# Quantised attention: the extra pieces of VectorE one step later, and more score rounding on ScalarE

### What does this kernel compute?

```python
def quantize(x, width=8, frac=4):
    q = jnp.clip(jnp.round(x * 16.0), -128, 127) / 16.0
    return x + jax.lax.stop_gradient(q - x)
...
xq = quantize(x)                                   # H = 16 heads of 8 columns
q = jnp.einsum('bnc,oc->bno', xq, quantize(Wq))    # k and v alike
attn = jnp.einsum('bhnd,bhmd->bhnm', quantize(q), quantize(k))
attn = jax.nn.softmax(quantize(attn * sm_scale), axis=-1)
attn = quantize(attn)
z = jnp.einsum('bhnm,bhmd->bhnd', quantize(attn), quantize(v))
out = jnp.einsum('bnc,oc->bno', quantize(z), quantize(Wproj)) + bproj
```

### Which lines change?

VectorE serves the pieces of stage D one step later than before, behind the next step's own work, and the stage gets one step more for that. The units that ScalarE rounds are no longer every third one: to those are added the steps in which VectorE serves a piece, 1 to 3 steps for each by a table. That makes 57 of 128 units instead of 43; the 14 new ones are 34, 37, 40, 79, 80, 95, 100, 103, 104, 116, 118, 119, 122 and 124. The other engines keep their pieces at the old steps.

```diff
-ACT_ROUNDS = 3
...
+VECTOR_STEPS = {"Q": 1, "K": 1, "V": 1, "P": 3, "scores": 2, "probs": 2, "out": 3, "gate": 3, "rank0": 1, "rank1": 1,
+                "rank2": 1, "gate2": 3}
+ACT_ROUNDS = sorted(set(range(0, 2 * UNITS, 3)) |
+                    {i + 1 + k for i, ps in PIECES["D"].items() for p in ps for k in range(VECTOR_STEPS.get(p[2], 0))
+                     if i + 1 + k < 2 * UNITS})
+ACT_ROUNDS_TO = [sum(a <= i for a in ACT_ROUNDS) for i in range(2 * UNITS)]
...
-STEPS = {"A": 4 * SLOTS * PAIRS + 19, "B": SLOTS * PAIRS + 6, "C": SLOTS * MT0 + 6, "D": 2 * UNITS + 13,
+STEPS = {"A": 4 * SLOTS * PAIRS + 19, "B": SLOTS * PAIRS + 6, "C": SLOTS * MT0 + 6, "D": 2 * UNITS + 14,
          "E": 0, "F": SLOTS * E1 * FT1 + 9}
...
         def rounded(rs, j):
 
-            by_act = j // ACT_ROUNDS + 1
-            return (rs["d_yv"], j + 1 - by_act) if j % ACT_ROUNDS else (rs["d_ya"], by_act)
+            by_act = ACT_ROUNDS_TO[j]
+            return (rs["d_ya"], by_act) if j in ACT_ROUNDS else (rs["d_yv"], j + 1 - by_act)
...
                     for i in range(STEPS["D"]):
-                        if i < 2 * UNITS and i % ACT_ROUNDS == 0:
+                        if i in ACT_ROUNDS:
                             act.wait_ge(rs["d_s"], i + 1)
...
-                        if i < 2 * UNITS and i % ACT_ROUNDS:
+                        if i < 2 * UNITS and i not in ACT_ROUNDS:
                             dve.wait_ge(rs["d_s"], i + 1)
...
-                        pieces("D", i)
+                        if i:
+                            pieces("D", i - 1)
```

### Where does the old version spend its time?

The page is one execution under the profiler, slowest core; times in us unless marked ns, Lnnn a source line. Parts: engine busy times, 40 slices in busy tenths (PEclk is TensorE's granted clock), DMA queues, the critical chain, the costliest instruction groups (busy, mean ns, idle before and its releaser), DMA issues.

```text
span 1462.0 us, 22285 instructions
## 1 busy us (share of the span) xinstructions
PE 1264.2 (86%) x6827; PEld 768.7 (53%) x6827; DVE 1000.8 (68%) x2587; ACT 781.1 (53%) x1537; POOL 620.7 (42%) x1007
## 2 busy tenths in 40 slices
PE   8999999997776677999889999999977665789998
PEld 3444566543434355777634445665434343557775
DVE  6666543556886768888765765445578867688887
ACT  1554344326776555666525643443367764566664
POOL 4224201115786444565622232011177863545554
PEclk9999999999998799999998999999989987999999
DMA  7000000000000011111100000000000000111111
GB/s 258 1 1 1 1 1 0 1 1 1 1 2 2 15 52 50 43 45 44 46 29 0 2 1 1 1 1 1 0 1 2 1 1 15 58 44 44 44 46 42
DMA packets 18152, 32.93 MB, mean 23 GB/s; under 512 B 1726, under 2 KB 6386, under 8 KB 17906
## 3 DMA queue, kind: packets, MB, share of 16 engines
q1 hardware_dynamic: 18034, 31.51, 6.7%
HBM read 30.45 MB, written 1.05 MB: 22 GB/s over the span
## 4 chain that ended last, share of the span: by engine, by line
PE 60%; DVE 13%; POOL 12%; issue 11%; ACT 4%; POOLq 0%; DVEq 0%; ACTq 0%
POOL shared_acf L1647 7%; PE low_banks L803 4%; PE low_banks L930 3%; PE low_banks L932 3%; PE low_banks L931 3%; PE bank L777 3%; PE low_banks L854 2%; PE bank L764 2%; PE bank L863 2%; PE bank L623 2%; PE low_banks L850 2%; PE low_banks L920 2%; PE low_banks L918 2%; PE low_banks L919 2%; PE low_banks L790 2%
## 5 line engine op out<-in xcount | busy, mean ns | idle before, releaser
L1647 POOL TENSOR_SCALAR shared_acf<-shared_acf,drin 128x512 bf16<-128x512 f32 x256 | 182.7, 714 | 84.7 <-DVE drin L1495 66.4
L1128 ACT ACTIVATE shared_acf<-shared_bd 128x512 f32<-128x512 int8 x256 | 160.4, 627 | 94.1 <-POOL shared_acf L1647 87.7
L886 PE MATMUL low_banks<-cb,shared_acf 128*128 128x128 bf16 x1024 | 109.8, 237 | 93.8 <-DVE shared_bd L1487 52.6
L886 PEld LDWEIGHTS low_banks<-cb,shared_acf 128*128 128x128 bf16 x1024 | 76.5, 106 | 165.4 <-POOL shared_acf L1647 87.6
L1681 POOL TENSOR_SCALAR hidden_r<-hid_extra 128x512 fp32r<-128x512 f32 x128 | 112.9, 882 | 98.1 <-ACT hid_extra L1142 56.5
L1417 DVE CUSTOM_DVE_ANT_0 low_banks<-low_banks,cb 128x128 f32<-128x128 f32 (+3 forms) x256 | 118.8, 519 | 24.3 <-PE low_banks L724 24.1
L930 PE MATMUL low_banks<-hidden_r,weights_r 128*128 128x512 f32 x256 | 105.0, 410 | 34.3 <-DVE hidden_r L1520 18.5
L1681 POOL TENSOR_SCALAR hidden_r<-shared_bd 128x512 fp32r<-128x512 f32 x128 | 95.6, 747 | 91.2 <-ACT shared_bd L1142 84.1
L1487 DVE COPY shared_bd<-low_banks 128x512 bf16<-128x512 bf16 x256 | 105.8, 416 | 30.2 <-PE low_banks L886 28.6
L1520 DVE TENSOR_TENSOR hidden_r<-hid_extra,hidden_r 128x512 fp32r<-128x512 f32 x128 | 97.6, 772 | 36.2 <-POOL hidden_r L1681 36.1
L1520 DVE TENSOR_TENSOR hidden_r<-shared_bd,hidden_r 128x512 fp32r<-128x512 f32 x128 | 89.6, 700 | 23.4 <-POOL hidden_r L1681 23.3
(11 more groups left out here) (266 smaller groups left out, 3291.7 us busy)
## 6 DMA issues: line engine op xcount, KB each, us to landing
w1F<-in_f_w SPq DMA_DIRECT2D x40, 256.0 KB, 2.5
w2F<-in_f_w SPq DMA_DIRECT2D x40, 256.0 KB, 2.6
X<-in_x SPq DMA_DIRECT2D x4, 256.0 KB, 3.2
wBk<-in_b_wk SPq DMA_DIRECT2D x1, 1024.0 KB, 9.8
out<-shared_acf SPq DMA_DIRECT2D x4, 256.0 KB, 3.1
cf<-in_const_f SPq DMA_DIRECT2D x1, 968.0 KB, 13.1
cb<-in_const_b SPq DMA_DIRECT2D x1, 864.0 KB, 14.6
small<-in_w_small SPq DMA_DIRECT2D x1, 709.0 KB
```

What stands on the lines that cost most here:

```text
L886: last = tr(bf_bank(2 + j % 2)[:, k * P:k * P + P], Pb[:, j % 4, k * P:k * P + P], ident_b)
L1128: av(Ed[:, j % 4, :], y8[:, j % 4, :], ACT.Exp, scale=1.0 / GRID, accum_out=dsum[:, j % 4:j % 4 + 1]).then_inc(rs["d_exp"], 1)
L1647: g.tensor_scalar(Pb[:, j % 4, :], Ed[:, j % 4, :], drin[:, j % 4:j % 4 + 1], 8.0, ALU.mult, ALU.add).then_inc(rs["d_p4"], 1)
```

### How long did it take before?

| what | before |
|---|---|
| time, median of 3 runs | 1458.74 us (1457.75 to 1462.71) |
| profiled execution, its own time | 1463.76 us |
| span of the profiled execution | 1462.0 us |
| PE busy | 1264.2 us (86%) |
| DVE busy | 1000.8 us (68%) |
| ACT busy | 781.1 us (53%) |
| POOL busy | 620.7 us (42%) |

### What was predicted before the run?

GpSimd sets the pace where attention flows, VectorE only around its extra pieces. Gate 3.4 us, 1 to 2 us of wait and 1.7 us elsewhere: some 6, about 4 us per stage, 8 of 1458.7; 1451 us, 1442 to 1460.

### Faster or slower?

Change in run time: -1.6%.

The kernel after takes 1438.67 us (median of 4 runs, 1434.45 to 1441.89) against 1458.78 us before in the same comparison (1457.75 to 1462.71): 20.1 us less. The ratio is 0.9842, with a 95% interval of 0.9818 to 0.9866, which is 19.5 to 26.5 us.

A forecast was written before the change was run, and what follows sets the result against it.

The forecast's parts named there:

- the roundings: Stage D: 14 roundings per stage leave VectorE, 9.5 us; 3.4 us counted around the gate, 1.7 us around projection and cross attention.
- the delay: Pieces of stage D: one more step, about 1 us, to become ready; counted as 1 to 2 us of the gate's wait.
- five added roundings around the projection and the cross attention: Stage D, projection and cross attention: half of five roundings counted as gain, 1.7 us, less what ScalarE then costs.
- Around the queries, keys and values GpSimd is already full, and nothing comes back.: Steps 33 to 40, next slot's queries, keys and values: GpSimd has no idle time left, so no gain there.
- VectorE matters by its reciprocal: Around VectorE's extra pieces: GpSimd idles 40.4 us ahead of its probabilities in 160 us, 31.6 us released by VectorE's reciprocal.
- Part of it is caught up again later.: Stage D: of some 6 us at most gained per stage, about 4 us remain after later catching up.
- The other side: ScalarE late by 0.3 us for each added rounding.: Runs of consecutive ScalarE roundings: late exponentials, 0.3 us or more for each of 14, about 1466 us; slower given 0.14.

### Why was the prediction wrong?

The direction was right: faster. The size was not: 1451 us was forecast, with 1442 to 1460 as the range, and the kernel took 1438.67 us. 8 us were expected, 20.1 came. Both terms of its sum, the roundings and the delay, did gain something, so the direction was not luck; the one held to be larger came out smaller, and the other several times as large.

**The main cause.** VectorE works in order, and in the old order a late or long piece stood ahead of the next unit's copy, reciprocal and rounding, on which the other engines wait. Moving the pieces behind those three, with VectorE's and ScalarE's work left as it was, shortened the two attention stages from 331.45 to 313.72 us, with VectorE busy 250.47 and 250.68 us, and the kernel by 14.0 us (1461.62 to 1447.62). Giving ScalarE the 14 extra roundings per stage with the pieces left where they were shortened the stages by 5.3 us and the kernel by 6.1 us (1461.62 to 1455.53). Within the noise the two add up to the 20.1 us that the whole change gained. The Trainium skill says in "PSUM — Partial Sum Buffer", section "Engine vs sequencer instructions", that the queues of ScalarE, VectorE and GpSimd are strictly first in, first out; the trace of the kernel before agrees, with a bank of turned probabilities that was full at 1091.68 us and copied out at 1093.94 us, right behind a piece.

**The step that failed: what the extra step of a piece is worth.** The prediction priced the delay at 1 to 2 us of one wait, the one ahead of the gate, and took the rest of its 4 us per stage from roundings that VectorE no longer does. That a piece gets time to become ready was right; the size was not. With the delay alone the two stages became 17.7 us shorter (14.0 us timed), that is 7 to 9 us per stage; with the roundings alone 5.3 us (6.1 us timed), some 3 us per stage. (The sum also counts five added roundings around the projection and the cross attention; there are six, which makes 0.3 us.) Six pieces waited in each stage, not eight, for 10.0 and 10.7 us together, and the delay alone brought these waits from 20.7 to 3.8 us.

Becoming ready is not the whole of it, and this was missing from the prediction. With each piece put behind the next step's copy and reciprocal, but ahead of its rounding, the waits stayed at 19.6 us and the stages were still 12.3 us shorter: what counts there is what VectorE had handed out before it stood in the wait. In the full change the waits are 18.0 us, hardly less than before, and the stages 24.7 us shorter.

**"Around the queries, keys and values GpSimd is already full, and nothing comes back."** This stretch, with the quantised x ahead of it, gave 6.5 us over the two rounds (72.6 to 66.1 us for the units 16 to 48), nearly as much as the gate with 7.4 us (75.2 to 67.8 us). The reading was taken from the wrong place: the window with 11 probabilities in 10 us, at 1125 to 1135 us, lies behind the pieces, which VectorE serves at 1102 to 1111 us in that round. The same view of the kernel before, placed there, has 7 probabilities and GpSimd busy with them for 4.35 of 10 us (window, length, busy time, PE clock, DMA, GB/s):

```profile
1102.00:1112.00 10.00, 4.35 (x7) 1.00 0.01 2
```

The gain there is the delay's: with it alone the stretch took 65.7 us, and the added roundings took nothing more off (66.1 us). A window must be placed by the instruction that it is meant to judge.

**VectorE matters by its reciprocal.** The prediction read GpSimd's idle time, 31.6 us of it per stage ended by the reciprocal, as its link to VectorE. With only the reciprocal of the next step put ahead of each piece the kernel was not faster (1470.28 beside 1466.08 us, ratio 1.0014, interval 0.9989 to 1.0039) and the stages took 331.29 us: 3.3 us gained around the output of the cross attention E were lost elsewhere. With only the copy of turned probabilities put ahead it took 1455.06 us beside 1466.08, and the stages 321.73 us. So the reciprocal as last releaser of GpSimd did not tell what to move: in the same queue it stood behind the copy, for which TensorE waited. How the 17.7 us of the delay split between copy, reciprocal and rounding stays open: by stages it is 9.7, 2.6 and 5.4 us, but these rest on one profiled execution each, the timed intervals do not tell them apart, and up to 4.4 us of the 9.7 us may be GpSimd's slow probabilities (last section), which that order avoids.

**"Part of it is caught up again later."** No giving back is seen. The steps almost without pieces between two of them took 31.7 us before and 31.3 us after, over both rounds.

**The other side: ScalarE late by 0.3 us for each added rounding.** It did not come. The full change, with the added roundings at the pieces, took 306.77 us in the two stages against 313.72 us for the delay alone, which leaves them out. Even with the 14 added roundings laid into steps without pieces the stages took 314.73 us, 1.0 us more for 28 roundings (4.1 us by the timed medians, not clear of noise), where 0.3 us each would be 8.4 us. In those steps the relief of VectorE brought nothing, so it counts only near the pieces.

The Trainium skill's rule in "Perfetto Trace Analysis", section "Identifying the Most-Contended Engine", is to take the engine with the highest occupancy first. VectorE was that engine in stage D, with 125.2 of 165.6 us, and relieving it did help by 5.3 us; but the larger part came with its busy time unchanged, so here the rule names the engine and not the remedy.

### What carries over to other kernels?

Where one engine serves a software pipeline and side work in one queue, look at what stands directly behind each side piece: put ahead of it what frees a buffer or feeds another engine, such as the copy that empties a bank of which there are only two. Try the instructions one by one and by stretch: here the reciprocal helped in one stretch and cost as much in others. Such a change of order costs no work, and a sum of busy times does not show its worth; the length of the stage with the engine's busy time unchanged does. Work moved to another engine paid here only in the steps in which the first one holds up the rest.

### What did the hardware show that was not expected?

TensorE's granted clock fell behind held-up turns. Before, behind the waits of 0.67 and 1.22 us at the quantised x, a 512-column matrix product took 0.63 us, where the same took 0.38 us ahead of them. The granted clock there, and at the same place with the copy ahead (window, length, busy times, clock, DMA, GB/s), first before:

```profile
1092.00:1100.00 8.00, 6.12 (x42) 3.74 (x42) 6.60 (x21) 6.43 (x20) 7.10 (x10) 0.79 0.00 1
```

then with the copy ahead of the piece:

```profile
1088.00:1096.00 8.00, 6.76 (x53) 3.44 (x53) 7.24 (x22) 6.69 (x20) 6.62 (x11) 1.00 0.00 1
```

In the one the clock stood at its lower level, 1.2 GHz, for a part of the window (0.79 on average, 0.57 between 1094.7 and 1098.5 us); in the other it stayed at 2.4 GHz (1.00). Over a whole stage it explains little: the two stages of the kernel before had mean granted clocks of 0.86 and 0.90 and took 165.57 and 165.88 us; after, 0.92 and 0.89 and 153.27 and 153.50 us.

GpSimd's probabilities take about 0.69 us each, but in the gate stretch some took far longer. The kernel before has one of 2.64 us in each stage, within this row of two:

```profile
1210.75 3.43 POOL L1647 TENSOR_SCALAR shared_acf<-shared_acf,drin 128x512 bf16<-128x512 f32 x2 [1.70 <-DVE drin L1495]
```

After the change there are three in each stage, of 1.72, 2.59 and 1.01 us:

```profile
1187.75 5.50 POOL L1654 TENSOR_SCALAR shared_acf<-shared_acf,drin 128x512 bf16<-128x512 f32 x3 [1.86 <-DVE drin L1501]
```

They ran while VectorE worked on the gate's 128x1024 instructions (the first of these starts at 1187.69 us), and with only the copy put ahead of the pieces none was slow. Against 0.69 us each, that is 3.2 us more of GpSimd's time per stage, where it was 2.0 us before. No run here shows why they are slow.
